# Two graph layers on one core: item features kept unweighted, weights and biases applied once per block of rows

### Which function is being tuned?

```python
h = item_feat @ W_item.T + b_item
u = relu(layernorm(x)) @ W_user.T + b_user
x1 = x + relu(adj @ h + u)

a = adj + eye(N)
d = a.sum(axis=1) ** -0.5                     # inf becomes 0
support = relu(layernorm(x1)) @ W.T + b
out = x1 + (d[:, None] * a * d[None, :]) @ support
```

### Which lines change?

The items are no longer weighted ahead of block 0. They arrive row-major, 256 KB for each column block, between the adjacency units of block 0, and are split there into `h_high` (ScalarE) and `h_low` (GpSimd); the whole copies are issued at the same place. So `z1` holds `adj @ items`. When a block is done, `mix` makes, for each chunk of 128 rows, three products in one PSUM region of 129 columns: the column sums of `fold` with `[1, b_item]` (degree and item bias), `z1` (copied to `r_t`) with `w_item`, and the normalised users (`u_t`) with `w_user`. It takes the place of the degree products, of the turning back of `r_t` and of the user product that was added to `z1`. VectorE then adds the user bias and, in a second instruction, applies the ReLU and adds `x`. In block 0 GpSimd makes the low part of every second split unit, where it made two out of three. Some later steps move to other unit numbers.

```diff
-                    pool = split and phase == 1 and u < UNITS - 1 and (u % 2 == 1 if b >= DENSE else splits % 3 != 0)
+                    pool = split and phase == 1 and u < UNITS - 1 and (splits % 3 != 0 if 0 < b < DENSE else u % 2 == 1)
...
+ITEMS = column_blocks(0)
+
+
+def items_ahead(k):
+
+    return [] if k % 2 else range(BLOCKS)[k // 2 + (k > 0):k // 2 + 2]
...
-            sp.dma_start(w_item, w_item_t).then_inc(w_item_in, 16)
-            for j in range(PIECES):
-                if j >= RAW:
-                    sp.wait_ge(h_mm, 2 * (j - RAW) + 2)
-                sp.dma_start(adj_sb[j % RAW][:, :], item_t[j]).then_inc(raw_in[j % RAW], 16)
-                if j == 0:
-                    for dst, src in ((wu[:, :], w_user_t), (wo[:, :], w_out_t), (bu[:, :], b_user)):
-                        sp.dma_start(dst, src).then_inc(consts_in, 16)
             for t in PLAN:
-                if t.at < RAW:
-                    sp.wait_ge(h_mm, min(2 * (PIECES + t.at - RAW) + 2, BLOCKS))
-                else:
+                if t.at < UNITS:
+                    for i in items_ahead(t.at):
+                        before = i - len(item_tmp)
+                        if before >= 0:
+                            sp.wait_ge(item_highs, before + 1)
+                            sp.wait_ge(item_lows, before + 1)
+                            if ITEMS[before] in NATIVE_ORDER:
+                                sp.wait_ge(whole_in[ITEMS[before]], landed(1))
...
+            def item_low(i):
+                pool.wait_ge(item_highs, i + 1)
+                for rows, lo, hi in spans(ITEMS[i]):
+                    at = slice(ITEMS[i] * CHUNKS * F + lo, ITEMS[i] * CHUNKS * F + hi)
+                    last = pool.tensor_tensor(h_low[0:rows, at], raw_items(i)[0:rows, lo:hi],
+                                              h_high[0:rows, at].bitcast(F32), ALU.subtract)
+                last.then_inc(item_lows, 1)
...
+                    if b == 0:
+                        for i in items_ahead(k):
+                            item_low(i)
                     if b:
-                        if k == 11:
+                        if k == 13:
                             degree_power(b - 1)
-                        if k == 15:
+                        if k == 16:
...
+            def item_high(i):
+                g = ITEMS[i]
+                act.wait_ge(items_in[i % len(item_tmp)], landed(i // len(item_tmp) + 1))
+                if g in NATIVE_ORDER:
+                    act.dma_start(whole_of(g), raw_items(i)[:, :]).then_inc(whole_in[g], 16)
...
+                    at = slice(g * CHUNKS * F + lo, g * CHUNKS * F + hi)
+                    last = act.activation(h_high[0:rows, at], raw_items(i)[0:rows, lo:hi], ACT.Copy)
+                last.then_inc(item_highs, 1)
...
-                    act.wait_ge(S["r_turned"], done(e - 1))
-                act.activation(r_t[:, 0:width(e)], z1[:, 0:width(e)], ACT.Relu, bias=bu[:, 0:1]).then_inc(
-                    S["r_relu"], 1)
+                    act.wait_ge(S["sup_mm"], done(e - 1))
+                act.activation(r_t[:, 0:width(e)], z1[:, 0:width(e)], ACT.Copy).then_inc(S["z_taken"], 1)
...
+                    if b == 0:
+                        for i in items_ahead(k):
+                            item_high(i)
                     if k == 3 and b:
+                        if b == 1:
+                            act.wait_ge(item_lows, BLOCKS)
+                            for g in NATIVE_ORDER:
+                                act.wait_ge(whole_in[g], landed(1))
                         half_of_sums(b - 1)
                         take_z(b - 1)
                     if k == 11:
...
             def degrees(e):
-                dve.wait_ge(S["deg_mm"], done(e))
+                dve.wait_ge(S["mixed"], done(e))
                 if e:
                     dve.wait_ge(S["d_made"], done(e - 1))
-                dve.tensor_scalar(deg0[:, :], ps_r[:, 0:CHUNKS], 1.0, 0.0, ALU.add, ALU.is_equal).then_inc(
-                    S["deg_zero"], 1)
+                sums = [(by_bank(deg0[0:rows, lo:hi], 1)[:, :, :, 0], by_bank(deg1[0:rows, lo:hi], 1)[:, :, :, 0],
+                         m[:, :, :, 0]) for rows, lo, hi, m in mixes(e)]
+                for zero, _, s in sums:
+                    last = dve.tensor_scalar(zero, s, 1.0, 0.0, ALU.add, ALU.is_equal)
+                last.then_inc(S["deg_zero"], 1)
                 dve.wait_ge(S["deg_zero"], done(e))
-                dve.scalar_tensor_tensor(out=deg1[:, :], in0=ps_r[:, 0:CHUNKS], scalar=1.0, in1=deg0[:, :],
-                                         op0=ALU.add, op1=ALU.add).then_inc(S["deg_safe"], 1)
+                for zero, safe, s in sums:
+                    last = dve.scalar_tensor_tensor(out=safe, in0=s, scalar=1.0, in1=zero, op0=ALU.add, op1=ALU.add)
+                last.then_inc(S["deg_safe"], 1)
 
             def first_residual(e):
-                dve.wait_ge(S["r_turned"], done(e))
-                dve.wait_ge(S["xr_in"], landed(e + 1))
+                if e == 0:
+                    dve.wait_ge(consts_in, landed(6))
+                dve.wait_ge(S["mixed"], done(e))
                 if e:
                     dve.wait_ge(S["x1_stored"], landed(e))
+                for rows, lo, hi, m in mixes(e):
+                    last = dve.tensor_tensor(
+                        by_bank(x1[0:rows, lo * F:hi * F], F), m[:, :, :, 1:1 + F],
+                        bu[0:rows, :].unsqueeze(1).unsqueeze(1).to_broadcast(list(m.shape[:3]) + [F]), ALU.add)
+                last.then_inc(S["first_sum"], 1)
+                dve.wait_ge(S["first_sum"], done(e))
+                dve.wait_ge(S["xr_in"], landed(e + 1))
                 for rows, lo, hi in spans(e):
-                    last = dve.tensor_tensor(x1[0:rows, lo:hi], ps_r[0:rows, lo:hi], x_in[0:rows, lo:hi], ALU.add)
+                    last = dve.scalar_tensor_tensor(out=x1[0:rows, lo:hi], in0=x1[0:rows, lo:hi], scalar=0.0,
...
-                        if k == 6:
+                        if k == 12:
...
-            pe.wait_ge(bias_rows_in, 32)
-            pe.wait_ge(w_item_in, 16)
-            pe.wait_ge(consts_set, 4)
-            for ps, row in ((ps_t, b_item_row), (ps_r, b_out_row)):
-                pe.matmul(ps[:, :], ones_row, row, start=True, stop=True).then_inc(bias_mm, 1)
-
-            for g in range(BLOCKS):
-                j = g // 2
-                if g % 2 == 0:
-                    pe.wait_ge(raw_in[j % RAW], landed(j // RAW + 1))
-                if g >= 4:
-                    pe.wait_ge(h_sum, g - 3)
-                for c, rows in chunks(g):
-                    at = (g % 2 * CHUNKS + c) * P
-                    last = pe.matmul(h_banks[g % 4][0:rows, c * F:(c + 1) * F], adj_sb[j % RAW][:, at:at + rows],
-                                     w_item, start=True, stop=True)
-                last.then_inc(h_mm, 1)
-            pe.wait_ge(consts_in, 48)
-            pe.wait_ge(h_low_made, BLOCKS)
-            for i, s in enumerate(whole_in):
-                pe.wait_ge(s, landed(sum(g % len(h_tmp) == i for g in NATIVE_ORDER)))
...
-            def degree_sums(e):
+            def mix(e):
+
+                if e == 0:
+                    pe.wait_ge(consts_in, landed(6))
+                else:
+                    pe.wait_ge(S["sup_bias"], done(e - 1))
+                    pe.wait_ge(S["h2_relu"], done(e - 1))
                 pe.wait_ge(S["fold_made"], done(e))
-                if e:
-                    pe.wait_ge(S["sup_bias"], done(e - 1))
+                pe.wait_ge(S["z_taken"], done(e))
+                pe.wait_ge(S["u_relu"], done(e))
                 for c, rows in chunks(e):
-                    last = pe.matmul(ps_r[0:rows, c:c + 1], fold[:, c * P:c * P + rows], ones_col[:, :],
-                                     start=True, stop=True)
-                last.then_inc(S["deg_mm"], 1)
-
-            def turn_r(e):
-                pe.wait_ge(S["r_relu"], done(e))
-                pe.wait_ge(S["deg_safe"], done(e))
-                turn_back(e, "r_turned")
+                    at = slice(c * P, c * P + rows)
+                    pe.matmul(mix_of(c, rows), fold[:, at], one_bi[:, :], start=True, stop=False)
+                    pe.matmul(mix_of(c, rows)[:, 1:1 + F], r_t[:, at], wi[:, :], start=False, stop=False)
+                    last = pe.matmul(mix_of(c, rows)[:, 1:1 + F], u_t[:, at], wu[:, :], start=False, stop=True)
+                last.then_inc(S["mixed"], 1)
 
             def turn_h2(e):
...
-                    pe.wait_ge(S["r_relu"], done(b - 1))
+                    pe.wait_ge(S["z_taken"], done(b - 1))
                 for k, t in enumerate(units):
                     if b:
-                        if k == 4:
-                            degree_sums(b - 1)
                         if k == 9:
-                            turn_r(b - 1)
-                        if k == 22:
+                            mix(b - 1)
+                        if k == 24:
```

(157 more changed lines are left out.)

7 lines of the change are left out of this document (1 added, 6 removed).

### What does the profiler show before the change?

How to read it: one execution, slowest core, us unless ns; L and a number is a source line. 1 busy time by engine, 2 the same in 40 slices (tenths; PEclk the granted TensorE clock), 3 DMA queues, 4 the chain that set the end, 5 groups by cost and what they waited for, 6 DMA issues and landing times.

```text
span 2314.3 us, 32457 instructions
## 1 busy us (share of the span) xinstructions
PE 2279.1 (98%) x10162; PEld 1814.5 (78%) x10162; DVE 2040.9 (88%) x3062; ACT 1625.1 (70%) x1877; POOL 1002.8 (43%) x574
## 2 busy tenths in 40 slices
PE   8999999999999999999999999999999999999998
PEld 5567777777787888888888888888896888888887
DVE  7899999999999999889888787877887998989997
ACT  4466666776887777777677666666676777777775
POOL 2567676786565556555455454545420000000001
PEclk9999999999999999999999999999999999999999
DMA  8898887787787777667676565656589999999997
GB/s 284 300 325 299 291 304 282 283 300 262 272 281 269 241 256 268 217 242 247 210 242 225 204 231 193 229 202 217 180 300 345 399 401 382 397 391 387 397 395 293
DMA packets 193008, 662.00 MB, mean 286 GB/s; under 512 B 22514, under 2 KB 23074, under 8 KB 192836
## 3 DMA queue, kind: packets, MB, share of 16 engines
q1 hardware_dynamic: 174944, 620.45, 75.1%
q10 hardware_dynamic: 12964, 23.48, 2.9%
q0 software_dynamic: 4928, 16.01, 1.8%
HBM read 641.74 MB, written 16.01 MB: 284 GB/s over the span
## 4 chain that ended last, share of the span: by engine, by line
PE 87%; DVE 4%; DMA 3%; issue 3%; POOL 1%; ACT 1%; ACTq 0%; SPq 0%; DVEq 0%; POOLq 0%
PE z L800 54%; PE z L807 27%; PE z L791 3%; DMA adj<-in_adj_main 2%; DVE acc L678 1%; POOL adj_low L354 1%; DVE adj_low L660 1%; PE ps_r L822 1%; PE z L875 1%; PE ps_r L849 1%; PE ps_t L817 1%; PE ps_r L830 1%; DVE x L646 1%; ACT adj_high L458 0%; DMA s_high<-x 0%
## 5 line engine op out<-in xcount | busy, mean ns | idle before, releaser
L458 ACT ACTIVATE adj_high<-adj 128x1024 fp32r<-128x1024 f32 (+2 forms) x1156 | 1169.5, 1024 | 456.8 <-PE z L800 199.3
L354 POOL TENSOR_TENSOR adj_low<-adj,adj_high 128x1024 fp32r<-128x1024 f32 (+1 forms) x382 | 896.1, 2354 | 696.7 <-ACT adj_high L458 687.0
L678 DVE TENSOR_TENSOR acc<-acc,adj 128x512 f32<-128x512 f32 (+1 forms) x1494 | 907.2, 677 | 3.3 <-DMA adj<-in_adj_main 0.7
L800 PE MATMUL z<-adj_high,h_high 128*128 128x512 f32 (+2 forms) x1728 | 700.7, 406 | 2.2 <-ACT adj_high L458 2.2
L800 PE MATMUL z<-adj_high,h_low 128*128 128x512 f32 (+2 forms) x1728 | 663.4, 385 | 0.0
L660 DVE TENSOR_TENSOR adj_low<-adj,adj_high 128x1024 fp32r<-128x1024 f32 (+2 forms) x432 | 504.4, 1188 | 59.0 <-ACT adj_high L458 35.9
L660 DVE TENSOR_TENSOR adj_low<-adj,ps_high 128x1024 fp32r<-128x1024 f32 (+2 forms) x342 | 394.7, 1154 | 178.4 <-PE z L807 142.6
L807 PE MATMUL z<-adj_low,h_high 128*128 128x512 f32 (+2 forms) x1728 | 528.7, 385 | 6.5 <-DVE adj_low L660 4.4
L800 PE MATMUL z<-adj_high,s_high 128*128 128x512 f32 (+1 forms) x1280 | 496.0, 388 | 1.9 <-ACT adj_high L458 1.9
L800 PE MATMUL z<-adj_high,s_low 128*128 128x512 f32 (+1 forms) x1280 | 492.3, 386 | 0.0
L467 ACT ACTIVATE ps_high<-adj 128x1024 fp32r<-128x1024 f32 (+2 forms) x342 | 330.8, 967 | 153.4 <-DVE adj_low L660 96.7
(11 more groups left out here) (92 smaller groups left out, 927.0 us busy)
## 6 DMA issues: line engine op xcount, KB each, us to landing
adj<-in_adj_main SPq DMA_DIRECT2D x1146, 512.0 KB, 5.0
adj<-in_adj_rest SPq DMA_DIRECT2D x46, 272.0 KB, 3.0
x_in<-in_x ACTq DMA_DIRECT2D x40, 256.0 KB, 5.0
adj<-in_item_t SPq DMA_DIRECT2D x10, 512.0 KB, 5.6
x_dram<-x ACTq DMA_DIRECT2D x20, 256.0 KB, 3.5
out_dram<-normed POOLq DMA_DIRECT2D x19, 256.0 KB, 5.5
part_dram<-part ACTq DMA_DIRECT2D x18, 256.0 KB, 2.8
x<-x_dram POOLq DMA_DIRECT2D x10, 256.0 KB, 6.5
```

The costliest lines, as they stand in the source:

```text
L354: pool.tensor_tensor(low(t), raw(t), high(t).bitcast(F32), ALU.subtract).then_inc(pool_lows, 1)
L458: act.activation(high(t), raw(t), ACT.Copy).then_inc(highs_made, 1)
L678: dve.tensor_tensor(acc[:, at], acc[:, at], raw(t)[:, at], ALU.add).then_inc(row_sums, 1)
L800: last = pe.matmul(z[:, 0:w], chunk(features[k], first + i)[0:t.rows, :], high(t)[:, i * w:(i + 1) * w], start=starts and i == 0 and k == ...
```

### How long did it take before?

| what | value |
|---|---|
| time, median of 3 (lowest, highest) | 2321.49 us (2320.66, 2322.4) |
| the profiled execution's own time | 2316.18 us |
| its span in the trace | 2314.3 us |
| busy: PE / DVE / ACT / POOL | 98% / 88% / 70% / 43% |
| chain that ended last: PE / DVE / DMA | 87% / 4% / 3% |
| adjacency unit, load from HBM | 512.0 KB |
| item piece, load from HBM, x10 | 512.0 KB |
| fastest of 40 slices, DMA | 401 GB/s, in the second pass |

### What happened to the run time?

Run time stayed within half a per cent, down by 0.4%.

| | before | after |
|---|---|---|
| median of 6 runs (lowest, highest) | 2320.53 us (2316.75, 2322.4) | 2310.92 us (2307.68, 2311.71) |
| ratio, 95% interval | | 0.996 (0.9948 to 0.9972) |
| span of the profiled execution | 2314.3 us | 2307.9 us |
| busy: PE / DVE / ACT / POOL | 98% / 88% / 70% / 43% | 98% / 89% / 70% / 44% |
| chain that ended last: PE / DVE / DMA | 87% / 4% / 3% | 80% / 8% / 4% |

What follows is read from the traces, one execution of each kernel.

What follows compares the result with a forecast made beforehand. The prediction bound block 0 by its 28.3 MB (85 us at 333 GB/s, 71 at 401), with VectorE needing about 70, and later blocks by TensorE or VectorE. Sum: -22 + 12 = -10 us, so 2311 us, range 2297 to 2325.

Steps and rivals of the forecast that it cites:

- Block 0, forecast 22 us earlier: Start of the kernel: 28.3 MB still to move, so block 0 closes at about 83 us (76 to 90) instead of 105.4.
- The tails, forecast 12 us: Each block's end: TensorE loses about 51 us of products and gains 63, so 12 us more over 20 blocks.
- TensorE was charged 0.6 us a block: TensorE's share in each block's tail: 12 us more over 20 blocks, 0.6 us each, charged whole.
- VectorE, forecast 0.68 us more in a block that it limits: Block tail: a second 128x512 VectorE instruction, 0.68 us a block, beside TensorE's cost where VectorE limits.
- Moved unit numbers: Later steps shifted to other unit numbers: taken as neutral, no time charged.
- The way to the other side: Block 0 at 333 GB/s or less, closing no earlier than 95 us; tails cost 17 us: 2328 us; slower given 0.14.

### Why was the prediction right, and where it was off?

**The cause of the measured outcome.** The kernel went from 2320.53 to 2310.92 us because block 0 closes 21.3 us earlier, at 84.1 instead of 105.4 us, and the dearer block tails give back about 11 us of it. The start was measured alone: with the new start and the old tail, in a kernel that leaves out the item weights and bias, the trace was 2296.6 us long, 11.3 us shorter than with the whole change. In the traces, 6.4 us apart, some 3.5 us more go that the tails do not explain; the medians, 9.6 us apart, do not show this loss, but put the tails at 13 to 15 us (the two kernels' medians lie 15.0 us apart, their gains over the kernel before, 22.8 and 9.6 us, 13.2).

**Block 0, forecast 22 us earlier: right, for the reason given, with some luck in the number.** The prediction held that the prologue's bytes stay, so that 28.3 MB bound block 0 between 71 and 85 us, and that with 4 us for the first loads and the last unit it would close at about 83 us, not 37 us earlier. The queues moved 399 to 404 GB/s in the windows from 10 to 70 us, the fast end of its bounds, which with its 4 us would have been 75 us. The close was 84.1 us because the ends were longer: 4.6 us passed before the queues ran full, and 10.3 us of work followed the last load that the block waited for, which landed at 73.74 us. A rate above the middle of the range and ends of 15 us instead of 4 offset each other. Without 4.2 MB of item loads block 0 closed 6.7 us earlier, so the queues do set its end. Nearly all of the gain comes from moving the items in between the units: with the items split ahead of the first adjacency load, block 0 closed at 103.9 us, only 1.5 us earlier than before, and the whole kernel took 2331.23 us. Taking the weighting out of the prologue without that overlap was worth less than the tail costs.

**The tails, forecast 12 us: about right as a sum, 11.3 us between the two traces that differ in the tail and 13 to 15 us by the medians, but the terms were mis-sized.** TensorE was charged 0.6 us a block. Where TensorE limits, in blocks 8 to 18 (it is busy for all 102.3 us of block 18), a block is 0.42 us longer with the new tail and not at all longer with the old one, so this term is a third smaller. The step that failed was to take the busy time of a group as the time it takes from its neighbours: the twelve products of `mix` were priced at 3.15 us and run from 1561.25 to 1563.85 us, 2.60 us. On the removed side the degree products, priced at 0.93 us, held TensorE for 0.81 us (1558.33 to 1559.14 us), and the turning back, priced at 0.60 us, for 0.35 us (1571.51 to 1571.86 us). The overstatements lie on both sides and largely cancel, which is why the difference was still near.

**VectorE, forecast 0.68 us more in a block that it limits: too small for the instruction, about right for the block.** The new instruction reads `x1` and `x_in`, both in SBUF, and took up to 2.9 us in blocks 1 to 6: the one at 252.73 us lasted 2.81 us and ended 0.55 us after a GpSimd subtraction of 2.40 us that had begun just ahead of it; in a late block, where such a subtraction had just ended, it took 0.69 us. With the first sum left in PSUM the same work took 0.76 us in every full block. So its length came from GpSimd's work and not from its shape. The Trainium skill, "SBUF — State Buffer", section "Who interferes with whom", says that a VectorE instruction with two SBUF inputs contends with a GpSimd instruction that reads SBUF; the trace agrees, 2.81 us against 0.76. The prediction had read its 0.68 us from an instruction with one operand in PSUM. Yet the price was small: taking the hold-up away brought block 7's close forward by 1.5 us only, and the kernel's time, 2308.59 us, is not clear of 2310.92. With the whole change block 7 closes 5.4 us later than with the new start and the old tail, about 0.8 us a block; how the rest of this divides between the second instruction as such, TensorE's products and the moved steps was not separated.

**That the start would cost nothing later: not quite.** With the old tail the lead over the kernel before shrank in the traces from 21.0 us at block 0's close to 18.8 us at block 6's, stayed there up to block 18, and was 17.7 us at the end. The prediction had no term for these 3.3 us. Their cause stays open, and so does whether they are more than the spread of single executions: by the medians that kernel is 22.8 us faster than the one before.

**Moved unit numbers, taken as neutral: no sign against it.** VectorE now waits 18.0 us for the degree sums and 20.1 us for the support products, where it waited 0.2 us each before, but 32.0 of these 38.1 us lie after 1000 us, where TensorE limits and the whole tail costs 0.42 us a block. The waits of VectorE in after, in the whole span (engine, line, what it waited for; us in total, times, longest):

```profile
DVE normed L658 <- PE ps_x L855: 20.1, 12, 2.6
...
DVE deg L628 <- PE ps_x L842: 18.0, 11, 3.1
```

**The way to the other side** wanted block 0 at 333 GB/s and a close at 95 us or later. Queues shared with the item loads ran at 399 to 404 GB/s; in the kernel before it was not they alone that limited at 333 GB/s, as TensorE (29.34 of 30 us) and VectorE (28.01 us) were nearly full in that window too. Nor do the whole copies wait in line with the units: ScalarE issues them, SyncE the units and the items. The tails cost 11 to 15 us, not 17.

### What carries over to other kernels?

A prologue is best priced by its bytes and by what it can run beside: here splitting the items ahead of block 0, without the weighting, gave 1.5 us, and letting loads and splits run under the first block's work gave 19.8 us more. A cost that is paid once a block has to be priced as the time between its neighbours' starts, in the blocks of each limit apart; the busy times of the pipelined products here overstated it (3.15 us against 2.60). A VectorE instruction that is to run beside GpSimd's SBUF work kept its time here when one of its operands stayed in PSUM (0.76 us against up to 2.91), though little of that reached the kernel's time.

### What did the runs show of the hardware?

A float32 residual of 128x512 took 0.69 us or up to 2.91 us, by whether and how long GpSimd was still in a 2.4 us subtraction when it began; it ended some 0.54 us after that. The load queues kept 399 to 404 GB/s for 60 us with 512 KB adjacency units, 256 KB item blocks and copies within SBUF mixed, as much as the 401 GB/s of the second pass's fastest slice. And the further 6.7 us that block 0 won without most of its item loads were gone four blocks later, while the 21 us won with the new start and the old tail lasted to block 18 but for 2.2 us: a lead is not simply carried on through the early blocks, in which VectorE was busy 96 to 99% and TensorE 94 to 97% of the time (blocks 1 to 4 of the kernel after). Why was not settled.
